# A hybrid two-layer network on one core: the picked-key attention loop with 64-number key rows, normalisation after the values, and another slot order

## The chip, the cores and the metric

One core of one Trainium2 chip. The time of a kernel is the device time of one execution in microseconds (us). TensorE (PE), VectorE (DVE), ScalarE (ACT), GpSimd (POOL) and the DMA queue of SyncE (SP) run their own instruction streams and meet at semaphores.

## The reference, cut to what matters

The program runs eight stages over 2048 tokens of width 128: a gated linear attention, a feed-forward net, a state-space layer, a feed-forward net, a **picked-key attention**, an integer feed-forward net, a linear attention and an integer feed-forward net. The change is in the picked-key attention. Cut to its core:

```
I = sum_h relu(q_i @ k_i.T) * idx_w[h]      # index scores, 4 heads; local 64 keys +inf, future -inf
idx = top_k(I, 96)                           # per query: 64 local keys and the 32 best of the past
c_kv, k_r = x @ W_dkv (32 wide), x @ W_kr (32 wide)
key_r = rotate(softplus(k_r[idx]), rank)     # rope by rank in the list, 32 wide
scores = (q_c @ (c_kv[idx] @ W_uk) + q_r @ key_r) * scale      # 8 heads
out = softmax(scores) @ (c_kv[idx] @ W_uv) @ W_out
```

The kernel folds W_uk into the query and W_uv with W_out into one matrix, so that a key is its 32 latent numbers and its rope part.

## The kernel before, in words

**Tiles and groups.** 2048 tokens are 16 tiles of 128 queries, and a tile is 8 groups of 16 queries: 128 groups, numbered n. A group has 4 blocks of 4 queries x 8 heads. For each block the 32 picked keys of each of 4 queries are 128 rows, fetched by one indirect DMA of POOL from key_table in HBM (`gather`, L545): 32 of them for a tile, 4 for a group, 16 for tile 0, whose first 64 queries all use the same rows (`first_rows` on SP, L477). That makes 496. G, the tile of the fetched rows, has two buffers, one for even tiles and one for odd. `gather(i)` waits for the indices of tile i (`i_idx`, L1737), and, for each group from tile 2 on, for the values matmuls of that group in tile i-2 (`a_pv`). A row has 96 numbers (ROW): 32 key rope numbers, the same 32 with their halves swapped, 32 latent.

**Set-up.** `topk_setup` runs over 4 chunks of 512 tokens: queries, keys, softplus, rotations of the queries (half on DVE, L1678 to L1680, half on POOL, L558 to L560), index queries and keys, the rotated window keys KL (DVE L1661, L1662), and the turned rows that SP stores to key_table. The indices of tiles 0 and 1 are made in it. SP loads the rope tables of all chunks at its beginning (L473 and the lines around it).

**The loop.** `topk` on each engine is a list of slots s, written out in full. Slot s does group n = s - ATTN_LAG, with ATTN_LAG 7, and beside it steps of the index search for a later tile (SLOT_STEPS). A planner gives each step a cost in numbers read, and spreads the steps of tiles 2 to 15 evenly over PICK_SLOTS = 118 slots. In a slot:
- DVE: `rows_rotate(n+2)` (L1748, one multiply of 128x384), `sum_invert(n-1)` (L1766), `row_max(n)` (mask and max L1758, scaled and negated L1761), then the search steps: sums L1713, L1716; MAX8 L1725, FIND_INDEX8 L1727, MATCH_REPLACE8 L1729.
- PE: `rows_turn(n+1)` (4 transposes, L891), `scores(n)`, `values(n-2)`, index scores, `probs_turn(n-1)` (L911, L912), and at the end of a tile `out_project`.
- ACT: `rows_copy(n+1)` (L1303), `probs_norm(n-1)` (L1314: the 128x208 probabilities times the inverse sum), `out_copy(n-2)` (L1329), `queries_regroup` (L1294), `index_relu` (L1286), `probs_copy(n-1)` (L1320, L1321), `probs(n)` (exp, L1309).

Every engine executes its list in order, so that an instruction that waits holds all behind it. DVE waits in `rows_rotate` until the gathers of the group have landed.

Of the kernel before, what the change touches and what calls it, by code (L numbers as in the profile page):

```python
# [26 lines left out]
P = 128  # L27
T = 2048
# [5 lines left out]
STORES_K, STORES_L, STORES_Q = 16, 32, 32  # L34
# [9 lines left out]
ROW = 2 * DR + DC  # L44
# [7 lines left out]
NEG = -1e30  # L52
LOWEST = -3e38
# [11 lines left out]
def shape_tables():  # L65
# [22 lines left out]
    for name, a in (("qg", q_g), ("ql", q_l)):  # L88
        t["cos_" + name] = np.tile(np.cos(a), (NH, 1)).astype(f32)
        t["sin_" + name] = np.tile(np.sin(a), (NH, 1)).astype(f32)  # L90
    c, s = np.cos(q_g), np.sin(q_g)
    t["key_rope"] = np.concatenate([c, c, -s, s]).astype(f32)
    a = (LW + np.arange(JG))[:, None] * theta[None, :]
    row = np.concatenate([np.cos(a), np.cos(a), -np.sin(a), np.sin(a), np.ones((JG, DC))], axis=1)
# [8 lines left out]
    t["score_mask"] = np.where(np.concatenate([own, near], 1), 0, NEG).astype(f32)  # L103
    t["score_mask_first"] = np.where(np.concatenate([own, first], 1), 0, NEG).astype(f32)

# [31 lines left out]
def hybrid_kernel(nc, d, out):  # L137
    with ExitStack() as ctx:
# [65 lines left out]
        def over(name, shape, dt=F32, parts=P):  # L204
# [54 lines left out]
        rope_tab = [part(4, C) for _ in range(NCH)]  # L259
        cq, raw = [part(C, parts=DCQ) for _ in range(2)], [part(C, parts=ROW) for _ in range(2)]  # L260
        k_abs = part(C, parts=2 * DR)
        q_abs, mu = part(2, C), [part(2, C) for _ in range(2)]
# [3 lines left out]
        rot, qt_sb, key_rope, rows = part(4, C), part(2, C), part(T, parts=2 * DR), part(4, ROW)  # L266
# [3 lines left out]
        relu, PTg = part(4, C), [part(P) for _ in range(2)]  # L270
        at[0] = ROPE
        G = [part(P // QD, ROW) for _ in range(2)]
        assert P // QD * ROW <= EARLY * 4 * C and 2 * (P // QD) * ROW <= (EARLY + 1) * 4 * C
        QL_in, QG_in = part(NH, P, parts=ROW), part(NH, P, parts=ROW)
        top8, idx_f, I_s = part(JG), part(JG), part(2, T)
        QL = part(NG, P, parts=ROW)
        Vloc = [part(NG, DC, parts=WIN) for _ in range(2)]
        PTl = [part(P, parts=WIN) for _ in range(2)]
        QG = part(NG, P, parts=ROW)
        GR = [part(4, ROW) for _ in range(2)]  # L280
        GT = [part(C, parts=ROW) for _ in range(2)]
        Sm = [part(KEYS) for _ in range(2)]
        Pr = [part(KEYS) for _ in range(2)]
        mx, nb, ssum, rsum = (part(2) for _ in range(4))
        OT = [part(NH, P, parts=DC) for _ in range(2)]
        early_I_s, early_relu = sq[:, :, 0:EARLY * P], inv_diag[:].rearrange("p u (b w) -> p (u b) w", w=EARLY * P)
# [60 lines left out]
        (t_w, t_wm, t_wc, t_cq, t_cqs, t_raw, t_ln, t_rawd, t_rows, t_rowss, t_iq, t_iqh, t_iqs, t_qp,  # L347
         t_mu, t_rot, t_rotg, t_qlat, t_qlats) = (
            sem("topk_" + n) for n in (
                "weights", "merged", "merged_copied", "cq", "cq_copied", "raw_keys", "softplus_log",  # L350
                "keys_ready", "key_rows", "key_rows_copied", "index_proj", "index_rounded", "index_split",
                "query_proj", "queries_positive", "rotated_window", "rotated_picked", "q_latent", "q_latent_copied"))
        t_tab = [sem(f"topk_rope_tables{c}") for c in range(NCH)]
# [8 lines left out]
        (a_rot, a_gt, a_gts, a_s, a_max, a_exp_s, a_pt, a_pts, a_pv, a_rsum, a_pn, a_otc, a_y, a_x) = (  # L362
            sem("attn_" + n) for n in (
                "rows_rotated", "rows_turned", "rows_turned_copied", "scores", "max", "probs", "probs_turned",
                "probs_copied", "values", "sum_inverted", "probs_normed", "out_copied", "projected",
# [3 lines left out]
            sem("lin_" + n) for n in (  # L369
                "q", "q_relu", "q_features", "kv", "k_features", "values", "keys_x_values", "weights_ready", "num_den",  # L370
                "num_copied", "den_inverse", "den_columns", "den_spread", "normed", "projected"))
# [9 lines left out]
        ATTN_LAG = NG - 1  # L381
        PICK_SLOTS = NG * NT - 10
        SLOTS = NG * NT + ATTN_LAG + 4

# [32 lines left out]
        for i in range(EARLY, NT):  # L417
            end = start + cost(SUMS[i + 1] + PICKS[i]) / per_slot
            spread(PICKS[i], start, end)
            spread(SUMS[i + 1], start, end)  # L420
            start = end
        for todo in SLOT_STEPS:
            todo.sort(key=lambda step: (step[1] != "rows", 2 * step[0] - (step[1] == "sum")))
# [3 lines left out]
        def regroups(s):  # L427


            i, at_ = divmod(s - ATTN_LAG, NG)  # L430
            i, pair = (i, 3) if at_ == 0 else (i + 1, at_ - 4)
            return (i, pair) if 0 <= i < NT and 0 <= pair < 4 and at_ != NG - 1 else None
# [4 lines left out]
        def turned_rows(i):  # L437
            return bank[5][:, 256:256 + P // QD] if i >= EARLY else bank[7][:, 4 * ROW:4 * ROW + P // QD]
# [13 lines left out]
        def _(sp):  # L452
# [12 lines left out]
            for n, dst in (("WuqT", WuqT), ("WukT", WukT), ("WuvT", WuvT), ("Wout", Wout)):  # L465
                sp.dma_start(dst, d[n]).then_inc(t_w, 16)
            for c in range(NCH):
                for k, n in enumerate(("cos_ql", "sin_ql", "cos_qg", "sin_qg")):
                    sp.dma_start(rope_tab[c][:, k, :], d[n][:, c * C:(c + 1) * C]).then_inc(t_tab[c], 16)
                sp.dma_start(key_rope[:, c * C:(c + 1) * C], d["key_rope"][:, c * C:(c + 1) * C]).then_inc(t_tab[c], 16)  # L470
            def first_rows():

                sp.wait_ge(t_store_k, STORES_K * (EARLY + 1))  # L473
                sp.wait_ge(t_rot, EARLY + 1)
                sp.wait_ge(t_rotg, EARLY + 1)
# [4 lines left out]

            for c in range(NCH):
                if c == EARLY:
                    first_rows()

                for rotated, stored_, k0, n in ((t_rot, t_store_q, 0, "l"), (t_rotg, t_store_g, 2, "g")):
# [3 lines left out]
                sp.wait_ge(t_rowss, c + 2)  # L489
                sp.dma_start(key_table[c * C:(c + 1) * C, :].rearrange("(b p) r -> p b r", p=P), rows)\  # L490
                    .then_inc(t_store_k, 16)
                sp.wait_ge(t_qlats, 2 * c + 2)
                for k in range(2):
                    sp.dma_start(q_lat[k * P:k * P + P, c * C:(c + 1) * C], qt_sb[:, k, :]).then_inc(t_store_l, 16)
            sp.wait_ge(t_store_q, STORES_Q * (NCH + 1))
            sp.wait_ge(t_store_g, STORES_Q * (NCH + 1))
            sp.wait_ge(t_store_l, STORES_L * (NCH + 1))
            sp.wait_ge(t_store_k, STORES_K * (NCH + 1))
            for i in range(NT):
# [3 lines left out]
                half = DR // 2  # L503
                for dst, n in ((QL_in, "l"), (QG_in, "g")):
                    for r in range(4):
                        src = q_rot[n][r % 2][:, i * P:(i + 1) * P].rearrange("(h f) t -> f h t", f=half)
                        sp.dma_start(dst[r * half:(r + 1) * half], src).then_inc(q_loaded, 16)
                    src = q_lat[:, i * P:(i + 1) * P].rearrange("(h c) t -> c h t", c=DC)
                    sp.dma_start(dst[2 * DR:ROW], src).then_inc(q_loaded, 16)
                if i >= 2:  # L510
                    sp.wait_ge(a_pv, NG * (i - 1))
                for g in range(NG):
                    s0 = max(i * P + g * GQ - LW, 0)
                    sp.dma_start(Vloc[b][:, g, :], key_table[s0:s0 + WIN, 2 * DR:ROW]).then_inc(v_loaded[b], 16)
# [13 lines left out]
        def _(pool):  # L528
# [23 lines left out]
            for c in range(NCH):  # L552
                pool.wait_ge(t_mu, c + 2)
                pool.wait_ge(t_tab[c], 80)
                pool.wait_ge(t_store_g, STORES_Q * (c + 1))
                cos, sin = rope_tab[c][:, 2, :], rope_tab[c][:, 3, :]
# [8 lines left out]
                if c == EARLY:  # L565
# [3 lines left out]
            pool.wait_ge(t_rot, EARLY + 2)  # L569
            gather(1)  # L570
            pool.wait_ge(t_store_k, STORES_K * (NCH + 1))
# [5 lines left out]
        def _(pe):  # L577
# [203 lines left out]
            def topk_setup():  # L781
                pe.wait_ge(s_tk, N_TK)
                pe.wait_ge(t_w, 64)
# [10 lines left out]
                def front(c):  # L794
# [9 lines left out]
                    mm(bank[1][0:ROW, :], Wkeys[:], xn[:, at_]).then_inc(t_raw, 1)  # L804
# [4 lines left out]
                def index(c):  # L809

                    for h in range(NIH):
                        if c >= 1:
                            pe.wait_ge(*((t_iqs, 5 * c), (t_qlats, 2 * c - 1), (t_qlats, 2 * c), (t_rowss, c + 1))[h])
# [6 lines left out]
                def back(c):  # L820
# [8 lines left out]
                    pe.wait_ge(t_rawd, c + 1)  # L829
                    for j in range(4):  # L830
                        last = pe.transpose(bank[7][:, j * ROW:(j + 1) * ROW], raw[c % 2][:, j * P:(j + 1) * P],
                                            ident[0:ROW, 0:ROW])
                    last.then_inc(t_rows, 1)

                def early(c):

                    if 1 <= c <= EARLY:
                        pe.wait_ge(t_rowss, c + 2)
                        index_turn(c - 1)
                    if c < EARLY:  # L840
                        pe.wait_ge(t_iqs, 5 * c + 5)
                        pe.wait_ge(t_mu, c + 3)
                        pe.wait_ge(t_rowss, c + 2)
# [42 lines left out]
            def rows_turn(n):  # L886
                pe.wait_ge(a_rot, n + 1)
                if n >= 2:
                    pe.wait_ge(a_gts, n - 1)
                for j in range(4):  # L890
                    last = pe.transpose(bank[2 + n % 2][0:ROW, j * P:(j + 1) * P], GR[n % 2][:, j, :], ident[:])  # L891
                last.then_inc(a_gt, 1)

            def scores(n):
                i, g = n // NG, n % NG
                pe.wait_ge(a_gts, n + 1)
                pe.wait_ge(a_q, 4 * i + g // 2 + 1)
                if n >= 3:
                    pe.wait_ge(a_otc, n - 2)
                s0 = max(i * P + g * GQ - LW, 0)  # L900
                sb_, w = score_bank(n), NH * QD
                mm(sb_[:, P:KEYS], QL[:, g, :], KL[:, s0:s0 + WIN])
                for j in range(4):
                    last = mm(sb_[j * w:(j + 1) * w, 0:P], QG[:, g, j * w:(j + 1) * w],
                              GT[n % 2][:, j * P:(j + 1) * P], tile_position=(0, j * w))
                last.then_inc(a_s, 1)

            def probs_turn(n):

                pe.wait_ge(a_pn, n + 1)  # L910
# [3 lines left out]
            def values(n):  # L914
# [5 lines left out]
                o_ = score_bank(n)[0:DC, 2 * P:3 * P]  # L920
# [1055 lines left out]
```

## Time and profile before

| | us |
|---|---|
| median of 3 runs | 1361.0 |
| lowest, highest | 1348.9, 1365.62 |
| the profiled execution, its time | 1370.29 |
| its span, first to last instruction | 1368.5 |

The span is 1.8 us less than the time of its own execution, and 7.5 us more than the median. Mean granted PE clock in it: 0.779 of full speed. Busy shares of the span: PE 80%, DVE 61%, ACT 54%, POOL 39%.

### The profile page before, as it was taken

What the parts mean: (1) busy time and instruction counts of PE and PEld (TensorE: products, weight loads), DVE (VectorE), ACT (ScalarE), POOL (GpSimd) and SP (SyncE); (2) the same over time, 40 slices, a digit from 0 to 9 for tenths busy, and PEclk for the clock granted to TensorE, in tenths of its full rate; (3) what the DMA queues carried; (4) which work ended last, traced back from release to release, by engine and by line L of the source; (5) the groups of instructions that cost most, each with busy time, mean ns of one, the idle gap of its engine ahead of it and who ended that gap; (6) DMA issues with size and microseconds to landing.
All of it is one profiled execution on the core that took longest, in us unless ns stands there. A gap on an engine that the chain in (4) does not pass through costs nothing. (4 is left out here: it accounts for less than half of the span.)

```text
span 1368.5 us, 20077 instructions
## 1 busy us (share of the span) xinstructions
PE 1099.3 (80%) x6808; PEld 784.3 (57%) x6808; DVE 830.5 (61%) x1764; ACT 737.0 (54%) x1795; POOL 529.0 (39%) x532
## 2 busy tenths in 40 slices
PE   6589989996999867857888887878787666688987
PEld 3178867671677422336677665666665555655544
DVE  2557655634555266688888986777676762236246
ACT  3833338761777344446666765655555544445235
POOL 2000000000000053877777777777777777600000
PEclk8578999995899656658878986776777555569799
DMA  6000000000000513453333333233333223100000
GB/s 210 0 1 1 1 1 1 1 1 0 1 1 0 154 35 96 118 102 61 64 64 67 64 64 64 45 60 65 66 66 64 46 59 65 37 31 0 1 1 31
DMA packets 74488, 61.99 MB, mean 45 GB/s; under 512 B 31570, under 2 KB 59028, under 8 KB 73876
## 3 DMA queue, kind: packets, MB, share of 16 engines
q1 hardware_dynamic: 58516, 36.31, 11.3%
q0 software_dynamic: 15872, 24.41, 9.1%
q8 instruction: 55, 0.90, 0.3%
q14 instruction: 45, 0.37, 0.1%
HBM read 52.53 MB, written 8.13 MB: 44 GB/s over the span
## 5 line engine op out<-in xcount | busy, mean ns | idle before, releaser
L545 POOL DMA_INDIRECT arena_lo<-key_table,idx_T x496 | 487.6, 983 | 159.4 <-issue 146.6
L579 PE MATMUL bank<-arena_lo 128*32 128x32 f32 (+6 forms) x1656 | 194.5, 265 | 7.7 <-ACT arena_lo L1321 2.8
L558 POOL TENSOR_TENSOR arena_lo<-arena_lo 128x512 f32<-128x512 f32 x8 | 11.8, 1472 | 477.2 <-DVE arena_lo L1656 476.9
L579 PEld LDWEIGHTS bank<-arena_lo 128*32 128x32 f32 (+5 forms) x1656 | 170.4, 159 | 42.4 <-ACT arena_lo L1321 15.9
L1748 DVE TENSOR_TENSOR arena_hi<-arena_lo,rank_rope 128x384 f32<-128x384 f32 x128 | 71.5, 559 | 120.3 <-DMA arena_lo<-key_table,idx_T 120.2
L911 PE MATMUL bank<-ident,arena_hi 128*128 128x128 f32 x128 | 49.0, 383 | 115.6 <-ACT arena_hi L1314 115.2
L1314 ACT ACTIVATE arena_hi<-arena_hi 128x208 f32<-128x208 f32 x128 | 59.6, 466 | 101.0 <-DVE arena_hi L1766 99.4
L891 PE MATMUL bank<-ident,arena_hi 128*96 128x128 f32 x512 | 105.4, 344 | 4.2 <-DVE arena_hi L1748 4.2
L911 PEld LDWEIGHTS bank<-ident,arena_hi 128*128 128x128 f32 x128 | 21.1, 164 | 150.6 <-ACT arena_hi L1314 148.3
L1303 ACT ACTIVATE arena_hi<-bank 96x512 f32<-96x512 f32 x128 | 74.5, 582 | 46.7 <-PE bank L891 46.6
L579 PE MATMUL bank<-index_k_hi,index_q 128*128 128x512 f32 (+5 forms) x160 | 85.2, 533 | 9.5 <-ACT arena_lo L1286 7.2
L1716 DVE SCALAR_TENSOR_TENSOR arena_lo<-arena_lo,iw 128x512 f32<-128x512 f32 (+4 forms) x114 | 75.6, 663 | 23.3 <-ACT arena_lo L1286 19.6
L1286 ACT ACTIVATE arena_lo<-bank 128x512 f32<-128x512 f32 (+4 forms) x152 | 74.9, 508 | 25.9 <-PE bank L579 23.6
L1309 ACT ACTIVATE arena_hi<-arena_hi 128x208 f32<-128x208 f32 x128 | 59.7, 466 | 51.6 <-DVE arena_hi L1761 51.2
L891 PEld LDWEIGHTS bank<-ident,arena_hi 128*96 128x96 f32 x512 | 76.1, 161 | 11.7 <-DVE arena_hi L1748 5.9
L1725 DVE MAX8 arena_lo<-arena_lo 128x8 f32<-128x320 f32 (+13 forms) x56 | 75.6, 1351 | 0.7
L1727 DVE FIND_INDEX8 idx_u<-arena_lo 128x8 uint32<-128x320 f32 (+13 forms) x56 | 75.7, 1351 | 0.0
L579 PE MATMUL bank<-index_k_lo,index_q 128*128 128x512 f32 (+5 forms) x160 | 70.1, 439 | 0.0
L579 PE MATMUL bank<-arena_hi 96*32 96x128 f32 x1024 | 67.2, 344 | 0.0
L579 PE MATMUL bank<-ln_diag,ones 128*128 128x512 f32 x64 | 47.0, 872 | 15.6 <-DVE ln_diag L1459 15.6
L1729 DVE MATCH_REPLACE8 arena_lo<-arena_lo 128x320 f32<-128x320 f32 (+13 forms) x42 | 56.3, 1342 | 0.0
L579 PE MATMUL bank<-arena_hi,arena_lo 32*128 32x128 f32 x256 | 53.4, 388 | 0.4 <-ACT arena_hi L1329 0.4
(257 smaller groups left out, 2429.5 us busy)
## 6 DMA issues: line engine op xcount, KB each, us to landing
arena_lo<-key_table,idx_T POOLq DMA_INDIRECT x496, 2.5
arena_lo<-q_l SPq DMA_DIRECT2D x64, 64.0 KB
arena_lo<-q_lat SPq DMA_DIRECT2D x32, 128.0 KB
arena_lo<-q_g SPq DMA_DIRECT2D x64, 64.0 KB
h<-in_h SPq DMA_DIRECT2D x2, 1024.0 KB, 8.0
q_l<-arena_hi SPq DMA_DIRECT2D x8, 256.0 KB, 2.6
q_g<-arena_hi SPq DMA_DIRECT2D x8, 256.0 KB, 3.5
q_lat<-arena_hi SPq DMA_DIRECT2D x8, 256.0 KB, 3.1
```

The costliest lines, as they stand in the source:

```text
L545: pool.indirect_dma_start(out=G[b][:, q, :], out_offset=None, in_=key_table[0:index_width(i), :], in_offset=bass.IndirectOffsetOnAxis(ap=i ...
L579: return pe.matmul(out_, lhsT, rhs, start=start, stop=stop, **kw)
L891: last = pe.transpose(bank[2 + n % 2][0:ROW, j * P:(j + 1) * P], GR[n % 2][:, j, :], ident[:])
L911: pe.transpose(score_bank(n)[:, 0:P], Pr[n % 2][:, 0:P], ident[:])
L1286: fn(relu_[:, u % 4, 0:w], bank[6 + u % 2][:, 0:w], ACT.Relu).then_inc(i_relu, 1)
L1303: fn(GT[n % 2], bank[2 + n % 2][0:ROW, :], ACT.Copy).then_inc(a_gts, 1)
L1309: fn(Pr[n % 2], Sm[n % 2], ACT.Exp, scale=SCALE, bias=nb[:, n % 2:n % 2 + 1], accum_out=ssum[:, n % 2:n % 2 + 1]).then_inc(a_exp_s, 1)
L1314: fn(Pr[n % 2], Pr[n % 2], ACT.Copy, scale=rsum[:, n % 2:n % 2 + 1]).then_inc(a_pn, 1)
L1716: ins = v.scalar_tensor_tensor(s_, r_, iw[:, h:h + 1], s_, ALU.mult, ALU.add)
L1725: steps.did(v.max(best, sc))
L1727: steps.did(v.max_index(idx_u[:, 8 * k:8 * k + 8], best, sc))
L1748: v.tensor_tensor(GR[n % 2], G[i % 2][:, 4 * g:4 * g + 4, :], rank_rope[:].unsqueeze(1).to_broadcast([P, 4, ROW]), ALU.mult).then_inc(a_ro ...
```

## The change

What it does, part by part:
- **Rows.** A row of key_table, G, QL, QG and KL has 64 numbers instead of 96 (32 rope, 32 latent). The rank rotation of the keys becomes three multiplies and an add in place, for two groups at once (`rows_rotate(m)`, m = n/2), instead of one multiply of 128x384 for each group. In the set-up the window keys are made by a multiply (`window_keys`) and a matmul with a constant matrix `key_comb`, copied to KL by ACT; one transpose more is not needed.
- **Turning rows.** Two blocks of 64 numbers are turned by one transpose of 128x128: 2 transposes for a group instead of 4, and one copy 128x256 instead of 96x512. The picked queries go to `QGz`, 128 partitions with zeros where the other block's rows are.
- **Softmax.** The scale and the sign are folded into the tables, so that L1761 goes. The probabilities are not normalised; the 128x32 output is, on its way out of PSUM (`out_norm`), then turned once per 4 groups (`out_turn`) and copied in 4 pieces of 32x128 (`out_copy`).
- **Slots.** ATTN_LAG 7 becomes 2, PICK_SLOTS 118 becomes 106, SLOTS 139 becomes 137. DVE does the search steps of the slot before, after `row_max`; sums over 4 in a slot go to the next. PE does `values(n-2)` first in each slot, ACT `out_norm(n-2)` first.
- **Queues.** The rope tables have one buffer: SP loads those of chunk c+1 when both rotations of chunk c are done. The queries of tile 0 are loaded in the set-up, after chunk 1's stores, and ACT regroups them before its first slot. `gather(0)` waits for key rows of chunk 0 alone.
- Semaphores of the linear attention are shared with those of the first stage (offsets USED), which adds no instruction.

```diff
-ROW = 2 * DR + DC
+RAW = 2 * DR + DC
+ROW = DR + DC
...
-        ATTN_LAG = NG - 1
-        PICK_SLOTS = NG * NT - 10
-        SLOTS = NG * NT + ATTN_LAG + 4
+        ATTN_LAG = 2
+        PICK_SLOTS = NG * (NT - 2) - 6
+        SLOTS = NG * NT + ATTN_LAG + 7
...
+            def rope_tables(c):
+                if c >= 1:
+                    sp.wait_ge(t_rot, c + 1)
+                    sp.wait_ge(t_rotg, c + 1)
                 for k, n in enumerate(("cos_ql", "sin_ql", "cos_qg", "sin_qg")):
+                    sp.dma_start(rope_tab[:, k, :], d[n][:, c * C:(c + 1) * C]).then_inc(t_tab, 16)
...
-                if c == EARLY:
-                    pool.wait_ge(t_store_k, STORES_K * (EARLY + 1))
-                    pool.wait_ge(t_rot, EARLY + 1)
+                if c == 2:
+                    pool.wait_ge(t_store_k, 16)
                     gather(0)
...
             def rows_turn(n):
-                pe.wait_ge(a_rot, n + 1)
-                if n >= 2:
-                    pe.wait_ge(a_gts, n - 1)
-                for j in range(4):
-                    last = pe.transpose(bank[2 + n % 2][0:ROW, j * P:(j + 1) * P], GR[n % 2][:, j, :], ident[:])
+                i, g = n // NG, n % NG
+                pe.wait_ge(a_rot, n // 2 + 1)
+                if n >= 1:
+                    pe.wait_ge(a_gts, n)
+                for p in range(2):
+                    pair = G[i % 2][:, 4 * g + 2 * p:4 * g + 2 * p + 2, :].rearrange("p j r -> p (j r)")
+                    last = pe.transpose(bank[2][:, p * P:(p + 1) * P], pair, ident[:])
                 last.then_inc(a_gt, 1)
...
                 for s in range(SLOTS):
                     n = s - ATTN_LAG
+                    if 0 <= n - 2 < GROUPS:
+                        values(n - 2)
                     if 0 <= n + 1 < GROUPS:
                         rows_turn(n + 1)
                     if 0 <= n < GROUPS:
                         scores(n)
-                    if 0 <= n - 2 < GROUPS:
-                        values(n - 2)
...
-            def probs_norm(n):
-                act.wait_ge(a_rsum, n + 1)
-                fn(Pr[n % 2], Pr[n % 2], ACT.Copy, scale=rsum[:, n % 2:n % 2 + 1]).then_inc(a_pn, 1)
...
+            def out_norm(n):
+                k, q = n // 4, n % 4
+                act.wait_ge(a_pv, n + 1)
+                act.wait_ge(a_rsum, n + 1)
...
+                fn(ON[k % 2][:, q * DC:(q + 1) * DC], score_bank(n)[:, 2 * P:2 * P + DC], ACT.Copy,
+                   scale=rsum[:, n % 2:n % 2 + 1]).then_inc(a_on, 1)
...
+                v.tensor_tensor(by_cos, keys, turns(0, DR), ALU.mult)
+                v.tensor_tensor(by_sin[:, :, 0:half], keys[:, :, half:DR], turns(DR, DR + half), ALU.mult)
+                steps.did(v.tensor_tensor(by_sin[:, :, half:DR], keys[:, :, 0:half], turns(DR + half, 2 * DR), ALU.mult))
+                v.tensor_tensor(keys, by_cos, by_sin, ALU.add).then_inc(a_rot, 1)
...
-                    if 0 <= n + 2 < GROUPS:
-                        rows_rotate(n + 2)
+                    if (n + 2) % 2 == 0 and (n + 2) // 2 < GROUPS // 2:
+                        rows_rotate((n + 2) // 2)
...
-                    for step in todo:
+                    for step in SLOT_STEPS[s - 1] if s else ():
                         pick(*step)
```

## Rows read from the trace of the kernel before

**Rows 1.** Stretch, length, busy us (count): PE, PEld, DVE, ACT, POOL; clock, DMA share, GB/s.
```profile
0.00:452.00 452.00, 387.82 (x2160) 281.92 (x2161) 238.01 (x404) 245.23 (x400) 7.93 (x12) 0.88 0.06 17
...
617.00:854.00 237.00, 195.36 (x1753) 154.16 (x1752) 204.77 (x511) 161.16 (x522) 181.75 (x182) 0.83 0.35 65
854.00:1135.00 281.00, 215.57 (x1707) 172.92 (x1706) 196.34 (x433) 154.68 (x499) 213.90 (x221) 0.68 0.31 60
...
1211.00:1368.00 157.00, 130.41 (x456) 76.37 (x455) 75.20 (x133) 68.46 (x128) 0.00 (x0) 0.87 0.04 14
```

**Rows 2.** All gathers, by line: durations in ns, then what their engine waited for.
```profile
L545 POOL DMA_INDIRECT arena_lo<-key_table,idx_T x496: 940/944/1458, 542.1 to 1192.0; - x166
...
  PE bank L579: 8.0, 13
```

**Rows 3.** The page's costliest groups of instructions: the gathers.
```profile
L545 POOL DMA_INDIRECT arena_lo<-key_table,idx_T x496 | 487.6, 983 | 159.4 <-issue 146.6
```

**Rows 4.** Timeline of POOL: start us, duration us; in brackets the idle time before.
```profile
562.50 1.27 POOL L558 TENSOR_TENSOR arena_lo<-arena_lo 128x512 f32<-128x512 f32 x1
...
571.07 1.13 POOL L545 DMA_INDIRECT arena_lo<-key_table,idx_T  x1 [0.27 <-POOL arena_hi L560]
...
617.08 0.94 POOL L545 DMA_INDIRECT arena_lo<-key_table,idx_T  x1 [4.37 <-PE bank L579]
...
1192.01 0.94 POOL L545 DMA_INDIRECT arena_lo<-key_table,idx_T  x1 [0.30 <-issue]
```

**Rows 5.** Groups of DVE's instructions in the loop, 595 to 1215 us: busy us, mean ns | idle before.
```profile
L1716 DVE SCALAR_TENSOR_TENSOR arena_lo<-arena_lo,iw 128x512 f32<-128x512 f32 (+4 forms) x109 | 72.6, 666 | 22.7 <-ACT arena_lo L1286 19.4
L1748 DVE TENSOR_TENSOR arena_hi<-arena_lo,rank_rope 128x384 f32<-128x384 f32 x128 | 71.5, 559 | 120.3 <-DMA arena_lo<-key_table,idx_T 120.2
...
L1761 DVE TENSOR_SCALAR arena_hi<-arena_hi 128x1 f32<-128x1 f32 x128 | 19.6, 153 | 4.4
```

**Rows 6.** Timeline of DVE: the rotations of groups 4, 52 and 60.
```profile
615.31 0.55 DVE L1748 TENSOR_TENSOR arena_hi<-arena_lo,rank_rope 128x384 f32<-128x384 f32 x1
...
814.96 0.56 DVE L1748 TENSOR_TENSOR arena_hi<-arena_lo,rank_rope 128x384 f32<-128x384 f32 x1 [3.43 <-DMA arena_lo<-key_table,idx_T]
...
854.02 0.56 DVE L1748 TENSOR_TENSOR arena_hi<-arena_lo,rank_rope 128x384 f32<-128x384 f32 x1 [1.50 <-DMA arena_lo<-key_table,idx_T]
```

**Rows 7.** Timeline of DVE in the set-up, and the index of tile 2.
```profile
552.22 0.69 DVE L1680 TENSOR_TENSOR arena_hi<-arena_lo 128x512 f32<-128x512 f32 x1
...
568.81 0.19 DVE L1737 CAST idx_T<-bank 128x32 uint32<-128x32 f32 x1 [4.22 <-PE bank L579]
...
569.71 1.64 DVE L1679 TENSOR_TENSOR arena_lo<-arena_lo 128x512 f32<-128x512 f32 x1
...
596.90 0.18 DVE L1737 CAST idx_T<-bank 128x32 uint32<-128x32 f32 x1
```

**Rows 8.** Timeline after the last gather, all engines.
```profile
1194.53 0.56 DVE L1748 TENSOR_TENSOR arena_hi<-arena_lo,rank_rope 128x384 f32<-128x384 f32 x1 [3.77 <-DMA arena_lo<-key_table,idx_T]
...
1200.60 0.16 DVE L1766 RECIPROCAL arena_hi<-arena_hi 128x1 f32<-128x1 f32 x1 [1.77 <-ACT arena_hi L1309]
...
1203.15 0.16 DVE L1766 RECIPROCAL arena_hi<-arena_hi 128x1 f32<-128x1 f32 x1 [1.77 <-ACT arena_hi L1309]
1203.35 0.47 ACT L1314 ACTIVATE arena_hi<-arena_hi 128x208 f32<-128x208 f32 x1 [0.23 <-DVE arena_hi L1766]
1203.82 0.27 ACT L1329 ACTIVATE arena_hi<-bank 32x128 f32<-32x128 f32 x1
1203.87 0.47 PE L911 MATMUL bank<-ident,arena_hi 128*128 128x128 f32 x1
...
1210.32 0.29 DVE L1771 TENSOR_TENSOR x<-x,bank 128x128 f32<-128x128 f32 x1 [7.00 <-PE bank L579]
```

**Rows 9.** DMA issues, 440 to 620 us: count, size of one, median us to landing.
```profile
q_g<-arena_hi SPq DMA_DIRECT2D x8, 256.0 KB, 3.5
...
arena_lo<-in_sin_qg SPq DMA_DIRECT2D x4, 256.0 KB, 7.2
```

More of the change, by code:

```diff
@@ L52 @@
 NEG = -1e30
+FAR = 1e30
+HIGHEST = 3e38
 LOWEST = -3e38
@@ L257, in hybrid_kernel @@
         ROPE = at[0]
-        rope_tab = [part(4, C) for _ in range(NCH)]
-        cq, raw = [part(C, parts=DCQ) for _ in range(2)], [part(C, parts=ROW) for _ in range(2)]
+        rope_tab = part(4, C)
+        SCRATCH = at[0]
+        cq, raw = [part(C, parts=DCQ) for _ in range(2)], [part(C, parts=RAW) for _ in range(2)]
+        q_abs, mu = part(2, C), [part(2, C) for _ in range(2)]
+        assert at[0] == SCRATCH + 5120
         k_abs = part(C, parts=2 * DR)
-        q_abs, mu = part(2, C), [part(2, C) for _ in range(2)]
+        G = [part(P // QD, ROW) for _ in range(2)]
+        rows = part(4, ROW)
+        UPPER = at[0]
         at[0] = TOPK
@@ L265, in hybrid_kernel @@
         at[0] = ARENA_LO
-        rot, qt_sb, key_rope, rows = part(4, C), part(2, C), part(T, parts=2 * DR), part(4, ROW)
+        rot, qt_sb = part(4, C), part(2, C)
+        LATE = at[0]
+        key_rope, kro = [part(C, parts=RAW) for _ in range(2)], part(C, parts=RAW)
+        key_comb = part(ROW, parts=RAW)
         at[0] = TOPK
-        relu, PTg = part(4, C), [part(P) for _ in range(2)]
-        at[0] = ROPE
[L272 to L281, printed above, removed]
+        relu = part(4, C)
+        top8, idx_f = part(JG), part(JG)
+        mx, ssum, rsum = (part(2) for _ in range(3))
+        ON = [part(P)]
+        assert at[0] <= ROPE
+        at[0] = ROPE
+        QL = [part(NG, P, parts=ROW) for _ in range(2)]
+        assert at[0] == SCRATCH
+        I_s, turn_t = part(2, T), part(2, 2 * (P // QD) // NG * DR)
+        assert at[0] <= SCRATCH + 5120
+        at[0] = UPPER
         Sm = [part(KEYS) for _ in range(2)]
         Pr = [part(KEYS) for _ in range(2)]
-        mx, nb, ssum, rsum = (part(2) for _ in range(4))
+        ON.append(part(P))
+        at[0] = ARENA_LO
         OT = [part(NH, P, parts=DC) for _ in range(2)]
+        PT, GT = [part(2 * P) for _ in range(2)], [part(2 * P) for _ in range(2)]
+        assert at[0] == LATE
+        QGz = [part(2 * NG, 2 * NH * QD) for _ in range(2)]
+        Vloc = [part(NG, DC, parts=WIN) for _ in range(2)]
+        QL_in, QG_in = part(NH, P, parts=ROW), part(NH, P)
         early_I_s, early_relu = sq[:, :, 0:EARLY * P], inv_diag[:].rearrange("p u (b w) -> p (u b) w", w=EARLY * P)
@@ L421, in hybrid_kernel @@
             start = end
+        for s in range(SLOTS - 1):
+            sums = [step for step in SLOT_STEPS[s] if step[1] == "sum"]
+            for step in sums[4:]:
+                SLOT_STEPS[s].remove(step)
+                SLOT_STEPS[s + 1].insert(0, step)
         for todo in SLOT_STEPS:
@@ L430, in regroups @@
             i, at_ = divmod(s - ATTN_LAG, NG)
[L431 to L432 removed]
+            return (i + 1, at_ - 4) if 0 <= i < NT - 1 and at_ >= 4 else None
         def score_bank(n):
@@ L502, in _ @@
                     sp.wait_ge(a_q, 4 * i)
[L503 to L509, printed above, removed]
+                    query_rows(i)
                 if i >= 2:
@@ L953, in topk @@
                         probs_turn(n - 1)
-                    if 0 <= n - 2 < GROUPS and (n - 2) % NG == NG - 1:
-                        out_project((n - 2) // NG)
-                    for i, what, _ in SLOT_STEPS[s]:
+                    if n >= 6 and (n - 6) % 4 == 0 and (n - 6) // 4 < GROUPS // 4:
+                        out_turn((n - 6) // 4)
+                    if n >= 13 and (n - 13) % NG == 0 and (n - 13) // NG < NT:
+                        out_project((n - 13) // NG)
+                    for i, what, _ in SLOT_STEPS[s - 1] if s else ():
                         if what == "turn":
@@ L1340, in topk @@
                         act.wait_ge(t_store_g, STORES_Q * (NCH + 1))
-                        act.wait_ge(t_store_k, STORES_K * (NCH + 1))
+                        act.wait_ge(t_store_k, 16 * NCH)
+                        for part_ in range(4):
+                            queries_regroup(0, part_)
+                    if 0 <= n - 2 < GROUPS:
+                        out_norm(n - 2)
                     if 0 <= n + 1 < GROUPS:
                         rows_copy(n + 1)
-                    if 0 <= n - 1 < GROUPS:
-                        probs_norm(n - 1)
-                    if 0 <= n - 2 < GROUPS:
-                        out_copy(n - 2)
                     if regroups(s):
                         queries_regroup(*regroups(s))
+                    if n >= 7 and n % 4 in (3, 0):
+                        first = 4 * ((n - 7) // 4) + (0 if n % 4 == 3 else 2)
+                        for m in (first, first + 1):
+                            if m < GROUPS:
+                                out_copy(m)
                     for i, what, k in SLOT_STEPS[s]:
```

328 lines of the change are left out of this document (194 added, 134 removed).

## The prediction

> **What bounds the kernel now.** I read the stretches first, then the gathers by line, POOL's timeline, and DVE's groups and timeline. Two thirds of the span lie in stages that the change leaves alone: 452 us before the picked-key attention and 157 us behind it [rows 1]. The loop is the rest. In it no engine looks full: from 854 to 1135 us PE is busy 215.6 of 281 us, DVE 196.3, ACT 154.7 and POOL 213.9 [rows 1]. The reader is to see that for POOL this share misleads. Its 496 gathers took 487.6 us, 983 ns each, and before almost each stand 0.30 us put down to "issue", 146.6 us in all [rows 3]: time in which it waited for no engine. Its real step is 1.28 us, its share while gathering practically 1. From 617.08 us, where tile 2 begins, to 1192.01 us there are 14 x 32 - 1 = 447 steps: 574.9 / 447 = 1.286 us [rows 4]. In the whole trace POOL waited for PE 8.0 us, 4.37 of them once, ahead of tile 2 [rows 2, 4]; the other 3.6 are the usual 0.30. A group needs 4 gathers, 5.14 us. DVE stood idle for landed gathers 120.2 us in the loop [rows 5]. So the loop's end is the start of tile 2's gathers, plus 448 gathers, plus a tail. Whatever shortens a slot elsewhere shortens DVE's idle time and nothing else.
>
> How fast would the loop go if rows were always there? Rotations of group 4 and group 52 start at 615.31 and 814.96 us, mostly before the attention has caught up with the gathers: 199.65 / 48 = 4.16 us a slot [rows 6]. That is the slack: 4.16 against 5.14.
>
> **The change, part by part.** The number of gathers stays 496, each with 128 indices. The sum has four terms.
>
> *Opening.* The DVE work of the rotated keys shrinks by one instruction a chunk (0.69 us by the nearest instruction of that size), and a matmul and two waits come in its place; I take these as even. Two queue changes matter. gather(0) no longer waits for chunk 1's key rows. But POOL's rotations of a chunk now wait for tables loaded after the previous chunk's rotations. Chunk 2's rotation on DVE ends at 552.22 + 0.69 = 552.9 us [rows 7]; then come four 256 KB stores (3.5 us to landing) and four loads of 256 KB (7.2 us to landing in a queue of 20) [rows 9]. Between 7.2 and 10.7 us, say 8.8, gives tables at 561.7; the six POOL instructions then take 571.07 - 0.27 - 562.50 = 8.3 us [rows 4], so POOL is free at 570 us. gather(1) also needs its indices, at 568.81 + 0.19 us [rows 7]. It began at 571.07 [rows 4]: -1 us. From below, indices and tables could both be 3 us earlier: -4. From above, loads late at both chunk borders: +8.
>
> *The hole ahead of tile 2.* gather(2) waited 4.37 us for the values of group 0 [rows 4], which stood in slot 9, with the index steps of slots 0 to 8 ahead of them on DVE. Now they stand in slot 4, and the indices of tile 2 (ready at 596.90 before [rows 7]) in slot 5. Tile 0's queries are loaded early. I count slot 0 from about 583 us and 4.5 us a slot: slot 5 ends at 610, when gather(1) is just done (570 + 32 x 1.286 = 611). So -4.4 us, bounds -4.4 and 0.
>
> *The gathers.* The shortest takes 940 ns, the median 944, the longest 1458 [rows 2]. The surplus over 944 is 487.6 - 496 x 0.944 = 19.4 us [rows 3]. DVE instructions that read two operands from SBUF are stretched by POOL too: 1.64 us at 569.71 beside POOL's rotation, against 0.69 alone [rows 7]. The change has more of these. A 384-number multiply is 0.559 us [rows 5], a 128-number DVE instruction 0.29 [rows 8], so 256 numbers are about 0.42, and the new rotation 2 x 0.42 + 2 x 0.29 = 1.42 us for two groups, instead of 1.12. L1716 with 72.6 us stays; 71.5 become 64 x 1.42 = 91 [rows 5]. I let the surplus grow with their sum, 163.6 / 144.1 = 1.135: +2.6 us. From below all surplus goes, -19.4; from above it doubles, +19.4.
>
> The Trainium skill bears on this place (SBUF — State Buffer, Who interferes with whom): a DVE instruction with two SBUF inputs contends with a GpSimd instruction that reads SBUF, and the loser blocks for the whole instruction. If every rotation multiply blocked a gather for its full length, this term would be the 19 us by which that work grows, in place of 2.6. The trace shows such meetings, but 19.4 us of surplus beside 144 us of such instructions, so that most block nothing.
>
> *The tail.* From the last rotation to the last addition: 1194.53 to 1210.32 + 0.29, 16.1 us [rows 8]. New: the rotation is 1.42 for 0.56 (+0.9); it frees four groups' worth of slots instead of three, and a slot there is 1203.15 - 1200.60 = 2.55 us (+2.6); a turn of the output (0.47) and three more copies of 0.27 (+1.3); the normalised copy 0.47, its inverse 0.16 and the negation 0.15 leave the chain, and a copy of about 0.27 comes in (-0.5) [rows 5, 8]. Sum +4.3, bounds 0 and +7.
>
> Sum: -1.0 - 4.4 + 2.6 + 4.3 = +1.5 us on a profiled execution of 1370.3 us. Its span is 7.5 us above the median of the runs, and I put the difference onto the median: 1361.0 + 1.5, rounded to 1362 us.
>
> **What I cost at nothing, and its cover.** Two transposes a group fewer, smaller copies, no copy of 128x208 in mid-chain: PE and ACT had slack already, all under the gathers. On DVE the search steps are packed from 118 slots into 106. In 617 to 854 us DVE was busy 204.8 us [rows 1], and the rotations of groups 5 to 59 fall there, 55 of them [rows 6]: 3.72 us a slot. What is neither rotation nor negation is 3.0; were it all search, times 118/106 is +0.3; the rotation adds 0.71 - 0.56 = 0.15; L1761 takes 0.15 away. 4.0 busy, and with the idle 0.44 of before some 4.5 us a slot. With "values first" PE stands still from its last turn of a slot until ACT has copied it, some 0.7 us; PE was busy 195.4 / 55 = 3.55 us a slot [rows 1], less two transposes, and stays under 4.5. ACT's sums wait for DVE only where two neighbouring slots hold more than 4 sums: 11 slots by the planner, perhaps 2 us each, +0.2 on the mean. 4.7 is still under 5.14, and the cover is 0.4 us a slot at worst.
>
> **Rivals.**
> 1. *The slots, not the gathers, set the pace.* PE waits for ACT's copy first thing, ACT's probabilities wait behind its relus, those for DVE's sums at the end of its slot; if this ring exceeds the gathers' pace, POOL waits for indices. The point: the indices of tile 15 are ready in slot 107, and gather(15) begins at 617 - 5 + 13 x 41.15 = 1147 us, so (1147 - 583) / 107 = 5.27 us a slot. At 5.6 they come at 1182, and the time is 1361 + 35 = 1396 us. For it: DVE was busy 86% of 617 to 854 us [rows 1]. Against it: PE and ACT lose work, and it needs 1.1 us a slot more than the pace of before.
> 2. *A gather of 256-byte rows is cheaper.* Were even 0.06 us of the 0.944 saved, 496 of them give 30 us: 1331 us. At full proportion, a third of 0.944, it is 156 us: 1205. For it: bytes drop by a third. Against it: 940 and 944 ns, minimum and median, look like a count of 128 indices, and no gather of another width is in the trace [rows 2]. The nearest value is no change.
> 3. *The opening is late.* The tables reach POOL and DVE late at each of three chunk borders, or ACT's early regrouping holds the first sums: +8 to +15 us, 1370 to 1376, still within 2%.
>
> **How the numbers follow.** Gather-bound as summed: 0.63. Rival 3: 0.08. Rival 1: 0.16, of which 0.02 stays within 2%. Rival 2: 0.13, of which 0.02 stays within 2%. The likeliest is 1362 us. Were all its terms at one end, their sum would be -28 or +34 us in place of +1.5; jointly I give it 1348 to 1376. The range for 8 in 10 reaches toward both rivals: 1342 to 1385. A measurement of this kernel can tell about 2% (27 us) from no change: faster 0.11, same 0.63 + 0.08 + 0.02 + 0.02 = 0.75, slower 0.14.
>
> **What the new profile would show.** Right: 496 gathers, least 940 and mean 980 to 1000 ns, 0.30 us "issue" between them, 570 to 582 us from tile 2's first to the last; tile 2's first gather at 612 us, within 5; DVE idle before its rotations for gathers, at least 30 us in all; 19 to 22 us from the last rotation to the last addition. Wrong: POOL idle over 10 us behind PE or DVE in the loop (rival 1); a minimum below 0.9 us (rival 2); tile 2's gathers begun after 620 us (rival 3).

## The result and the profile after

The changed kernel takes 1414.1 us (median of 10 runs) against 1361.6 us before (10 runs): ratio 1.038, 95% interval 1.034 to 1.042. The forecast was 1362 us with a range to 1385. Of the cases written ahead it is rival 1, slots slower than the gathers, that came; it had been given 0.16. A few executions of each kernel, before and after alike, lie more than 1.5% above its fastest; the table of experiment 6 leaves them out.

First the stretches of the profiled execution of the changed kernel (span 1413.0 us), cut where those of before were cut, except for the last two. The columns are those of [rows 1].

```profile
617.00:854.00 237.00, 214.91 (x1279) 142.19 (x1279) 169.34 (x419) 116.96 (x342) 167.85 (x174) 0.51 0.25 44
854.00:1135.00 281.00, 256.45 (x1584) 167.31 (x1585) 209.89 (x452) 141.98 (x420) 203.56 (x211) 0.53 0.27 47
1135.00:1193.00 58.00, 51.42 (x355) 32.59 (x354) 24.89 (x81) 26.00 (x83) 43.98 (x47) 0.50 0.33 56
```

The reader is to see three things against [rows 1]. PE is busy 214.9 of 237 us with fewer instructions (1279 for 1753). Its granted clock is 0.51, where it was 0.83, so it ran almost all the time at 1.2 GHz. And in this first stretch POOL, DVE and ACT are all less busy: they wait for somebody. The gathers, as in [rows 2 and 3]:

```profile
L596 POOL DMA_INDIRECT arena_lo<-key_table,idx_T x496: 938/944/1747, 531.0 to 1204.0; - x166
...
  PE bank L628: 35.8, 25
```
```profile
L596 POOL DMA_INDIRECT arena_lo<-key_table,idx_T x496 | 481.8, 971 | 181.5 <-issue 144.1
```

A gather costs what it cost (median 944 ns), but POOL now waits 35.8 us for PE in 25 places, for the values of the tile two before, which free its buffer. The timelines, to set beside [rows 4, 6 and 8]: POOL's first gather of tile 2 and its last, DVE's masks of groups 8, 48, 60, 104 and 120, and the loop's last addition.

```profile
563.55 1.14 POOL L596 DMA_INDIRECT arena_lo<-key_table,idx_T  x1 [0.27 <-POOL arena_hi L611]
...
605.58 0.94 POOL L596 DMA_INDIRECT arena_lo<-key_table,idx_T  x1 [0.30 <-issue]
...
1203.98 0.94 POOL L596 DMA_INDIRECT arena_lo<-key_table,idx_T  x1 [0.30 <-issue]
```
```profile
630.26 0.38 DVE L1856 CUSTOM_DVE_ANT_0 arena_lo<-bank,score_mask 128x208 f32<-128x208 f32 x1 [0.76 <-PE bank L628]
...
857.16 0.38 DVE L1856 CUSTOM_DVE_ANT_0 arena_lo<-bank,score_mask 128x208 f32<-128x208 f32 x1
...
915.64 0.36 DVE L1856 CUSTOM_DVE_ANT_0 arena_lo<-bank,score_mask 128x208 f32<-128x208 f32 x1
...
1148.52 0.38 DVE L1856 CUSTOM_DVE_ANT_0 arena_lo<-bank,score_mask 128x208 f32<-128x208 f32 x1
...
1218.53 0.38 DVE L1856 CUSTOM_DVE_ANT_0 arena_lo<-bank,score_mask 128x208 f32<-128x208 f32 x1 [2.08 <-PE bank L628]
...
1258.19 0.29 DVE L1870 TENSOR_TENSOR x<-x,bank 128x128 f32<-128x128 f32 x1 [8.46 <-PE bank L628]
```

So a slot with search steps takes (857.16 - 630.26) / 40 = 5.67 us in the first part of the loop and (1148.52 - 915.64) / 44 = 5.29 us in the later part, both over the gathers' 5.14; between them (groups 48 to 60) it is 4.87 us. A slot without search steps takes (1218.53 - 1148.52) / 16 = 4.38 us. The 44.5 us between the two spans come apart like this:

| part | before | after | difference | forecast |
|---|---|---|---|---|
| to tile 2's first gather | 617.1 | 605.6 | -11.5 | -5.4 |
| from it to the last gather | 574.9 | 598.4 | +23.5 | +2.6 |
| from there to the end of the last addition | 18.6 | 54.5 | +35.9 | +4.3 |
| the rest of the program | 157.9 | 154.5 | -3.4 | 0 |

Where the time of a slot goes is seen in PE's own stream. Two stretches of one slot, PE only: its last transpose of the slot, and the values matmul that is first in the next.

```profile
697.29 0.42 PE L966 MATMUL bank<-ident,arena_lo 128*80 128x128 f32 x1
...
698.25 0.63 PE L628 MATMUL bank<-arena_hi 80*128 80x32 f32 x2 [0.53 <-ACT arena_hi L1393]
```

PE turns the probabilities last (L966), ACT copies them (L1393), and what PE does next is just what needs that copy. Nothing else is in the queue to fill the hole. The groups of 700 to 800 us give it for all: PE was idle 8.9 us ahead of the values matmuls of 17 slots. Below, first those values matmuls, then one form of index matmul, after and before.

```profile
L628 PE MATMUL bank<-arena_hi 80*128 80x32 f32 x32 | 10.1, 410 | 8.9 <-ACT arena_hi L1393 8.9
...
L628 PE MATMUL bank<-index_k_hi,index_q 128*128 128x512 f32 x20 | 15.1, 754 | 0.0
```
```profile
L579 PE MATMUL bank<-index_k_hi,index_q 128*128 128x512 f32 x24 | 13.6, 565 | 0.0
```

The first fence is of the changed kernel, the second of the kernel before: the same index matmul takes 754 ns in the one and 565 ns in the other. So two things make PE's slot long: the hole, and matmuls that last longer.

### The profile page after: what moved, and what is told of

Read it like the earlier page. It is cut to its first block and busy times, and to the rows that moved or that the text cites. A ratio compares the mean times of both kernels' runs of the same rounds, so it can differ in the third digit from the quotient of the medians.

```text
span 1413.0 us, 19741 instructions
## 1 busy us (share of the span) xinstructions
PE 1208.9 (86%) x6592; PEld 785.7 (56%) x6592; DVE 829.5 (59%) x1765; ACT 706.0 (50%) x1607; POOL 523.2 (37%) x532
## 5 line engine op out<-in xcount | busy, mean ns | idle before, releaser
L596 POOL DMA_INDIRECT arena_lo<-key_table,idx_T x496 | 481.8, 971 | 181.5 <-issue 144.1
L628 PE MATMUL bank<-arena_hi 128*32 128x128 f32 (+2 forms) x1288 | 169.1, 415 | 59.5 <-ACT arena_hi L1393 59.4
L628 PEld LDWEIGHTS bank<-arena_hi 128*32 128x32 f32 (+2 forms) x1288 | 88.9, 170 | 130.0 <-ACT arena_hi L1393 83.0
L1856 DVE CUSTOM_DVE_ANT_0 arena_lo<-bank,score_mask 128x208 f32<-128x208 f32 x124 | 46.3, 373 | 171.3 <-PE bank L628 170.9
L628 PE MATMUL bank<-arena_lo 64*128 64x80 f32 (+6 forms) x376 | 118.9, 432 | 1.6 <-DVE x L1985 0.8
L628 PEld LDWEIGHTS bank<-arena_lo 64*128 64x128 f32 (+3 forms) x376 | 78.6, 266 | 58.1 <-issue 48.9
L944 PE MATMUL bank<-ident,arena_lo 128*128 128x128 f32 x256 | 86.0, 439 | 0.0
L628 PEld LDWEIGHTS bank<-index_k_hi,index_q 128*128 128x128 f32 x160 | 47.3, 295 | 45.0 <-issue 37.6
L1379 ACT ACTIVATE arena_hi<-bank 128x256 f32<-128x256 f32 x128 | 49.1, 384 | 36.0 <-PE bank L944 35.7
L1393 ACT ACTIVATE arena_hi<-bank 128x256 f32<-128x256 f32 x128 | 48.6, 380 | 32.1 <-PE bank L966 31.8
L1386 ACT ACTIVATE arena_lo<-arena_lo 128x208 f32<-128x208 f32 x128 | 59.6, 466 | 3.0 <-DVE arena_lo L1856 2.4
L628 PEld LDWEIGHTS bank<-arena_hi,arena_lo 32*128 32x128 f32 x256 | 54.1, 317 | 7.2 <-issue 5.6
```

The source lines that it names most:

```text
L596: pool.indirect_dma_start(out=G[b][:, q, :], out_offset=None, in_=key_table[0:index_width(i), :], in_offset=bass.IndirectOffsetOnAxis(ap=i ...
L628: return pe.matmul(out_, lhsT, rhs, start=start, stop=stop, **kw)
L944: last = pe.transpose(bank[2][:, p * P:(p + 1) * P], pair, ident[:])
L1379: fn(GT[n % 2], bank[2][:, 0:2 * P], ACT.Copy).then_inc(a_gts, 1)
L1386: fn(Pr[n % 2], Sm[n % 2], ACT.Exp, scale=-1.0, bias=mx[:, n % 2:n % 2 + 1], accum_out=ssum[:, n % 2:n % 2 + 1]).then_inc(a_exp_s, 1)
L1393: fn(PT[n % 2], score_bank(n)[:, 0:2 * P], ACT.Copy).then_inc(a_pts, 1)
```

## The experiments

Two theories stood after the result. **Order**: values first opens the hole in PE, and that makes the slots long. **Rows**: the narrow-row instructions and the low clock make them long, whatever the order.

**1. Both orders undone.** PE: rows, scores, values; ACT: rows, then the normalising copy.

```diff
-                    if 0 <= n - 2 < GROUPS:
-                        values(n - 2)
                     if 0 <= n + 1 < GROUPS:
                         rows_turn(n + 1)
                     if 0 <= n < GROUPS:
                         scores(n)
+                    if 0 <= n - 2 < GROUPS:
+                        values(n - 2)
...
+                    if 0 <= n + 1 < GROUPS:
+                        rows_copy(n + 1)
                     if 0 <= n - 2 < GROUPS:
                         out_norm(n - 2)
-                    if 0 <= n + 1 < GROUPS:
-                        rows_copy(n + 1)
```

> The changed kernel with the order of before: PE turns rows, scores, then values; ACT copies rows, then normalises. Theory 'order': values first puts PE's wait for ACT's copy of the probabilities (0.5 us a slot) into PE's stream, PE's granted clock stays at 1.2 GHz, and 5.1 us of work a slot make 5.6 us slots. Undone, the hole closes, the clock comes back over 0.76, the slots fall under the gathers' 5.14 us: ratio 0.99 to 1.01. Rival 'rows': the narrow-row matmuls and copies themselves leave PE at the low clock, whatever the order: ratio 1.025 to 1.045, clock 0.67 to 0.72.

Ratio 1.002 (0.998 to 1.005). The time is that of before, but the clock is not (0.705 over the whole span, where "order" expected over 0.76): half of each theory holds. The stretch 617 to 854 us of this run, and its masks of groups 8 and 48:

```profile
617.00:854.00 237.00, 223.90 (x1499) 158.72 (x1491) 197.04 (x484) 130.34 (x397) 180.89 (x185) 0.58 0.26 49
```
```profile
626.47 0.35 DVE L1856 CUSTOM_DVE_ANT_0 arena_lo<-bank,score_mask 128x208 f32<-128x208 f32 x1
...
822.93 0.36 DVE L1856 CUSTOM_DVE_ANT_0 arena_lo<-bank,score_mask 128x208 f32<-128x208 f32 x1
```

4.91 us a slot, just under 5.14, with PE busy 223.9 of 237 us at a clock of 0.58. POOL waited 2.1 us for PE where it was 35.8. So the order alone does not make the low clock, something else in the changed loop has a part in it; but without the hole the slots go under the gathers all the same.

**2. PE's order alone undone**, ACT's new order kept.

> The changed kernel with PE's order of before (values third) and ACT's new order kept (normalising copy first). Theory 'order' on PE alone: as the run with both undone, ratio 0.99 to 1.01. If ACT's place matters: ACT now waits first thing for values that come third on PE, its row copies come late, and the ratio is over 1.02.

Ratio 1.012 (1.004 to 1.019; 4 runs, three of them at 1364 to 1371 us and one at 1385), its profiled span 1362.2 us, its tile-2-to-last-gather stretch 569 us. Nearer to the first run than to the changed kernel: PE's order carries most. Whether ACT's place costs a remaining per cent here these few runs don't settle.

**3. ACT's order alone undone**, values still first on PE.

> The changed kernel, values first on PE as in it, and on ACT the row copy ahead of the normalising copy, as before. Theory 'hole': ACT's place of the normalising copy is no matter, since the hole is PE's: ratio 1.03 to 1.045. If ACT's order were the cause: 0.99 to 1.01.

Ratio 1.039 (1.029 to 1.048): ACT's order gives nothing back while PE's stands.

**4. The hole closed in another way.** Values stay first on PE; the probabilities are turned ahead of the index matmuls, and ACT copies them ahead of its relus.

```diff
+                    if 0 <= n - 1 < GROUPS:
+                        probs_turn(n - 1)
                     for i, what, k in SLOT_STEPS[s]:
                         if what == "sum":
                             index_scores(i, k)
-                    if 0 <= n - 1 < GROUPS:
-                        probs_turn(n - 1)
...
+                    if 0 <= n - 1 < GROUPS:
+                        probs_copy(n - 1)
                     for i, what, k in SLOT_STEPS[s]:
                         if what == "sum":
                             index_relu(i, k)
-                    if 0 <= n - 1 < GROUPS:
-                        probs_copy(n - 1)
```

> The changed kernel, values still first on PE and the normalising copy still first on ACT, but PE turns the probabilities of group n-1 before the slot's index matmuls and ACT copies them before its relus. Theory 'hole': what costs is that PE's last work of a slot is followed by ACT's copy, for which the next slot's values wait (0.52 us a slot in the changed kernel). Here the copy lies under the index matmuls and the hole is closed: slots under 5.0 us, POOL waits for PE under 3 us, ratio 0.99 to 1.01. Rival 'late scores': values first delays the scores, and with them DVE and ACT, by the values' length; that is not undone here: ratio 1.025 to 1.04.

Ratio 1.002 (0.997 to 1.007). This is the run that decides for the hole and against "late scores": the scores still come after the values, and the time is back. POOL waited 2.1 us for PE, as expected. PE's wait for ACT's copy in 617 to 854 us, first the changed kernel, then this one:

```profile
L628 PE MATMUL bank<-arena_hi 128*32 128x128 f32 (+1 forms) x420 | 53.5, 415 | 21.6 <-ACT arena_hi L1393 21.5
```
```profile
L628 PE MATMUL bank<-arena_hi 128*32 128x128 f32 (+1 forms) x538 | 56.4, 365 | 2.2 <-ACT arena_hi L1393 2.0
```
```profile
618.35 0.35 DVE L1856 CUSTOM_DVE_ANT_0 arena_lo<-bank,score_mask 128x208 f32<-128x208 f32 x1
...
798.63 0.36 DVE L1856 CUSTOM_DVE_ANT_0 arena_lo<-bank,score_mask 128x208 f32<-128x208 f32 x1
```
```profile
617.00:854.00 237.00, 218.55 (x1614) 150.89 (x1613) 209.19 (x510) 141.41 (x427) 181.05 (x184) 0.64 0.30 51
```

4.51 us a slot. The hole was 21.5 / 42 = 0.51 us; the slot lost 1.16. So the hole's removal takes more than its own length with it, and the last line shows what: PE was busy 218.55 / (237 / 4.51) = 4.16 us a slot, where the changed kernel has 5.14 (worked out below). Of the 1.16 us 0.98 are thus the same matmuls taking less time, at a clock of 0.64 instead of 0.51 (those of the values 365 ns in the mean against 415), and only 0.18 are less idle time, since other waits took part of the hole's place. That the clock rose when the hole closed is seen here; why it did is not shown.

**5. Values first in the kernel before.**

> The kernel before, with values(n-2) first in each slot on PE and nothing else. Theory 'order': the clock falls in the loop (overall from 0.78 to under 0.74) and the time rises, ratio 1.01 to 1.05. Rival 'rows': order is no matter where the gathers set the pace: ratio 0.995 to 1.005, clock 0.76 to 0.80.

Ratio 1.002 (0.998 to 1.005), clock 0.776. As "rows" expected, and against "order". The next experiment shows why it is no evidence against the hole.

**6. Fewer gathers.** Every fourth gather of tiles 2 to 15 is left out, 112 of 496; the attention then reads old rows in their places. Four kernels had it: before, before with values first, changed, and changed with the hole closed as in experiment 4. DVE then waits for three landed gathers a group instead of four.

```diff
+                    if i >= 2 and q % 4 == 3:
+                        continue
                     pool.indirect_dma_start(
```

> The kernel before without every fourth gather of tiles 2 to 15 (112 of 496 left out, the attention then reads old rows there). If POOL's gathers set the end of the loop, as the prediction says of the kernel before: the gathers of a group take 3.86 us instead of 5.14, the slots (4.16 us) become the pace, ratio 0.93 to 0.95 (-70 to -95 us). If something else did: 0.99 to 1.0.

> The kernel before without every fourth gather of tiles 2 to 15, and with values first on PE. With all gathers the order cost it nothing (ratio 1.0016). If that was because the gathers covered it: over 20 us slower than the 1267 us with the old order. If the order costs nothing in the old loop anyway (its DVE sets the slots): within 8 us of 1267 us.

> The changed kernel without every fourth gather of tiles 2 to 15 (112 of 496 left out). If PE's slots of 5.6 us set its pace: nearly nothing is gained, ratio to before 1.025 to 1.04. If the gathers still set it: ratio 0.96 to 0.98.

> The changed kernel with the hole closed (probabilities turned and copied ahead of the index work) and without every fourth gather of tiles 2 to 15 (112 left out). The kernel before fell by 91 us to 1267 us with the same gathers left out. If the changed loop is still slow on PE at its low clock under the gathers (slots of about 4.7 us): only 20 to 40 us are gained, 1320 to 1340 us. If closing the hole gave PE all its room back: 1255 to 1280 us.

| kernel | all gathers, us | 112 left out, us | difference |
|---|---|---|---|
| before | 1358 | 1257 | -101 |
| before, values first | 1365 | 1329 | -36 |
| changed | 1414 | 1404 | -10 |
| changed, hole closed | 1355 | 1324 | -31 |

(With gathers left out the first two are single executions, the last two medians of two; executions of one kernel lie up to 21 us apart.) Line one shows that the gathers did set the end of the loop before; the drop is a little more than the 70 to 95 us expected. Line three shows that they no longer do. Line two against line one: once the gathers don't cover it, values first costs the old loop 72 us. PE's rows for it in 617 to 854 us of the profiled executions (1277 and 1350 us), old order, then values first:

```profile
L581 PE MATMUL bank<-arena_lo 128*32 128x32 f32 (+2 forms) x696 | 65.5, 235 | 4.4 <-ACT arena_lo L1323 2.2
```
```profile
L581 PE MATMUL bank<-arena_lo 128*32 128x32 f32 (+2 forms) x588 | 62.8, 254 | 30.8 <-ACT arena_lo L1323 30.8
```

The clock of that stretch is 0.84 in the one and 0.72 in the other: in the old loop too it fell with the hole, once the gathers did not cover it.

Line four: with the hole closed the changed loop has some room, but far less than the old one (1324 against 1257 us). The expectation for it, 1320 to 1340 us if PE is still slow at its low clock, was met. A part of it stands at the loop's end: slots without search (groups 104 to 120) take 4.38 us here as in the changed kernel, at a clock of 0.50, against 3.14 us at 0.76 in the kernel before. They have no index matmuls under which ACT's copy could lie, and PE waits for it (0.56 us in one such slot) in both.

**7. Work added to PE.** First the first matmul of each index score issued twice, then the values' five matmuls issued twice.

```diff
+                mm(bank[6 + u % 2][:, 0:w], q, k_hi[:, s0:s0 + w], True, True)
                 mm(bank[6 + u % 2][:, 0:w], q, k_hi[:, s0:s0 + w], True, False)
```

> The changed kernel with the first matmul of each index score issued twice (160 more 128x512 matmuls, 0.65 us each in its profile at the low clock, 143 of them in the loop). If PE at its low clock sets the slots and the clock does not move: +93 us, ratio 1.10. If the low clock comes from too little dense work on PE: the clock rises over 0.75 and the ratio stays under 1.06. If gathers or DVE set the slots, PE has room: ratio 1.04.

> The changed kernel with the values' matmuls of each group issued twice in the place where it has them (5 more matmuls a group: one 80x32 and four 128x32, together about 0.65 us at the low clock). The doubled index pass, 93 us of added work, made the kernel faster (ratio 1.019 in place of 1.038) and raised the clock in the loop. If any added work on PE raises the clock: ratio 1.02 to 1.035 and a clock over 0.72. If PE's time in a slot is simply a sum at the low clock: 125 x 0.65 = 80 us more, ratio 1.09 to 1.10.

The first made the kernel faster: ratio 1.019 (1.014 to 1.025) for 1.038, with 143 matmuls more in the loop and a clock of 0.743 over the whole span, just short of the 0.75 expected. The second made it slower: 1.114 (1.106 to 1.122), 108 us more than the changed kernel, where the plain sum was 80. The stretches, the doubled index pass, then the doubled values:

```profile
617.00:854.00 237.00, 211.52 (x1398) 144.16 (x1399) 174.43 (x432) 121.08 (x356) 173.60 (x178) 0.63 0.26 48
854.00:1135.00 281.00, 247.25 (x1790) 165.66 (x1789) 220.27 (x488) 151.53 (x451) 213.28 (x218) 0.69 0.26 49
```
```profile
617.00:854.00 237.00, 215.64 (x1493) 147.41 (x1493) 151.16 (x377) 102.00 (x299) 144.61 (x152) 0.51 0.21 41
```

The clock column tells it: 0.63 and 0.69 with more index matmuls, 0.51 with more of the small ones. And the hole had stayed. PE's wait for ACT's copy in 617 to 854 us of the first run:

```profile
L628 PE MATMUL bank<-arena_hi 128*32 128x128 f32 (+1 forms) x440 | 49.2, 369 | 24.4 <-ACT arena_hi L1394 24.3
```

24.3 us in 44 slots, no less a slot than the 21.5 in 42 of the changed kernel, while these matmuls take 369 ns instead of 415. So the low clock is a part of the loss by itself: raising it won back half of the loss with the hole in place and at the price of more work. That any added work raises the clock fell with the second run.

**8. Both cures together**: values third, and the probabilities turned early.

> The changed kernel with values third on PE and rows copied first on ACT (as in the run with both undone), and the probabilities turned and copied ahead of the index work. Each half alone gave 1.002. Since the gathers set the pace in both, nothing more is to be had there: 0.995 to 1.003. If their slots were still part of the time behind the last gather, it gains 5 to 10 us: 0.990 to 0.995.

Ratio 1.004 (1.000 to 1.007; 12 runs). Nothing is gained beyond either cure, as expected where the gathers set the pace, and no version here beats the kernel before.

## Why the prediction was wrong

*What bounds the kernel*: right for the kernel before, wrong for the changed one. 1.286 us a gather and a loop that ends with them were borne out by the 101 us that 112 gathers less gave. They would have been 144 us had the slots (4.17 us there for groups 8 to 48, against 3.86 for three gathers) not become the bound in their turn. In the changed kernel the slots are the bound, from about 709 us on, where POOL's first long wait for PE stands.

*The opening*, -5.4 us: right in sign, mis-sized. It measured -11.5; tile 1's gathers began at 563.6 us, not at 570. The hole ahead of tile 2 went, as forecast. The excess came from a place that the sum did not have. 2.9 us stand before the stage, where nothing was changed. In the first chunk of the set-up the same two matmuls with Wdq took, before and after:

```profile
468.50 1.97 PE L579 MATMUL bank<-xn,Wdq 128*64 128x512 f32 x2 [1.42 <-ACT arena_lo L1230]
```
```profile
462.70 1.07 PE L628 MATMUL bank<-xn,Wdq 128*64 128x512 f32 x2 [1.42 <-ACT arena_lo L1296]
```

The granted clock was 0.50 in 460 to 472 us before and 0.95 in 457 to 466 us after, and DVE's first instruction on that chunk came at 472.9 instead of 482.3 us. Whether the change did that or the one execution that was profiled is open.

*The gathers' surplus*, +2.6 us: wrong in sign. It is 481.8 - 496 x 0.944 = 13.6 us now, 19.4 before, although DVE's work with two operands from SBUF grew in the loop from 144 to 159 us. The bound from the page's rule (SBUF — State Buffer, Who interferes with whom, in the Trainium skill), 19 us more, is further off still. The same section of the Trainium skill has a sentence that I should have weighed: it infers that a DVE tensor_tensor takes only the read interface, while descriptors need the write interface. The fall of the surplus goes with that, but does not show it.

*What I cost at nothing*: this is the step that failed. "PE was busy 3.55 us a slot, less two transposes, and stays under 4.5." The 3.55 us had been measured at a mean clock of 0.83, and I carried them over as if they would hold at any clock. The next line of [rows 1] could have warned me: at 0.68 it has 215.57 / (281 / 5.14) = 3.94 us a slot. At 0.51 the changed loop's slot has 214.9 / (237 / 5.67) = 5.14 us of PE work (that the gathers' pace is the same number is chance), and behind it the hole of 0.51 that I had named (0.7) and hidden under DVE's time. Their sum is 5.65 of the 5.67 us that the slots took. DVE, on which I had based the 4.5, waited 171 us for PE ahead of its masks in the loop.

*The tail*, +4.3 us: mis-sized by the same error. I used 2.55 us for a slot without search. It was 4.38, and at the last gather 10 groups had not had their masks, where it was 3 before: +35.9 us.

*Rival 1*: of its ring the first link (PE waits first thing for ACT's copy) and its price (35 us at 5.6 us a slot) were right in kind; the runs gave 5.67 and 44.5. The next links were small: in the loop ACT's relus waited 125 us for PE and 20 us for DVE's sums. Its point of decision was wrong. Not the indices of tile 15 decided (ready at 1155, ten us before their first gather), but the values that free G's buffers, 35.8 us, and the backlog at the end. Both begin below 5.27 us a slot, so that I gave the case too little. The argument that "PE and ACT lose work" counted instructions; PE did lose them and got slower.

*Rivals 2 and 3* did not come: a gather took 938 ns at least and 944 in the median as before, and tile 2's began at 605.6 us.

## What to carry to other kernels

A PE busy time is worth something only with the clock at which it was measured: before PE is called covered, work out its time a slot at the lower level too, and see whether the cover still holds. In a stream that runs in order, never put first in a slot what needs the answer to the last thing of the slot before; either move that last thing earlier or put other work between. And where a slow queue sets the pace, a kernel's order may look free; leave some of the queue's work out and time it again to see what it costs.

## What the runs showed of the hardware

- Added work on PE shortened this kernel: 143 more index matmuls in the loop, clock 0.51 to 0.63 and 0.53 to 0.69, ratio 1.038 to 1.019.
- With values third PE was busy 223.9 of 237 us at a granted clock of 0.58; in the kernel before 195.4 of 237 us at 0.83 [rows 1]. What in the changed loop keeps the clock down was not settled: its order has a share (0.51 with the hole, 0.64 without it), doubling the values matmuls left it at 0.51, and the narrower rows, the one bank for turned rows and the normalisation after the values were not tried one by one.
- POOL's gathers kept their 944 ns with rows of 256 bytes for 384, and the 0.30 us ahead of each.
